# The middle and low parts of split q and k move from VectorE to ScalarE and GpSimd

## The edit

For every half but the two of the first batch, VectorE only takes the remainder. ScalarE casts it to the middle part in a step of its own (`KM`, `QM`), and GpSimd subtracts that for the low part. The remainder of q is written to a tile of its own (`WTfirst`, free by then), that of k stays in `rest`. The new steps have places in the list, and `STK` stands behind them.

```diff
--- before.py
+++ after.py
@@ -119,11 +119,11 @@
            ([("UST", 0, i - 1)] if i else [])]
     ub = steps("UB", 0, NI)
     fill[0] = (sel[1:3] + [("LV", 1, 0)] + sel[3:5] + [("XN", 1, 0)] + sel[5:] +
-               [("XT", 1, 0), ("CT", 1, 0), ("KP", 1, 0), ("QP", 1, 0), ("STK", 1, 0)] +
-               [("KA", 1, 0), ("CM", 0, 0), ("SELB", LOW - 1, 0), ("SELB", LOW - 1, 1)])
+               [("XT", 1, 0), ("CT", 1, 0), ("KP", 1, 0), ("QP", 1, 0)] +
+               [("KA", 1, 0), ("KM", 1, 0), ("QM", 1, 0), ("STK", 1, 0), ("CM", 0, 0), ("SELB", LOW - 1, 0), ("SELB", LOW - 1, 1)])
     fill[1] = (weave(steps("DTR", 0, 2) + ub, [("VM", 0, 0), ("C1", 0, 0)] + steps("VP", 1, 2)) +
                ust[:6] + [("MP", 0, 0)])
-    fill[2] = ust[6:] + [("KP", 1, 1), ("QP", 1, 1), ("KB", 1, 0)] + steps("BASE", 0, NT)
+    fill[2] = ust[6:] + [("KP", 1, 1), ("QP", 1, 1), ("KB", 1, 0)] + steps("BASE", 0, NT)[:2] + [("KM", 1, 1), ("QM", 1, 1)] + steps("BASE", 0, NT)[2:]
     fill[3] = ([("STK", 1, 1)] + steps("UT", 0, 4) + [("XL", 2, 0), ("XL", 3, 0), ("CM", 1, 0), ("VM", 1, 0)] +
                [("LX", 2, 0), ("LX", 3, 0), ("LV", 2, 0), ("XN", 2, 0)])
     fill[0] = weave(fill[0], dst[12:14])
@@ -139,14 +139,15 @@
         out = [("OT", p, 0)] + steps("OP", p, NT)
         if more:
             first[n] = [("CT", x, 0)] + f2
-            project = [("XT", x, 0), ("KP", x, 0), ("QP", x, 0), ("STK", x, 0)]
+            project = [("XT", x, 0), ("KP", x, 0), ("QP", x, 0)]
             fill[n] = ((out + project if b == 1 else project + out) +
+                       [("KM", x, 0), ("QM", x, 0), ("STK", x, 0)] +
                        [("LV", p + 3, 0), ("YN", p, 0), ("MP", b, 0), ("KA", x, 0)])
             if b == 1:
                 fill[n] = weave(fill[n], late)
             fill[n + 1] = (steps("VP", x, 2) + steps("BASE", b, NT) +
                            [("KP", x, 1), ("QP", x, 1)] + (steps("DB", 0, 4) if b == 1 else []) +
-                           [("YT", p, 0), ("XN", x + 1, 0)][:1 + (x + 1 < NB)])
+                           [("YT", p, 0), ("XN", x + 1, 0)][:1 + (x + 1 < NB)] + [("KM", x, 1), ("QM", x, 1)])
             fill[n + 2] = [("STK", x, 1), f1[:NI // 2], ("KB", x, 0), f1[NI // 2:]]
             fill[n + 3] = [("CM", x, 0)] + steps("F2", p, NT)[:NT // 2] + [("VM", x, 0)]
         else:
@@ -320,6 +321,7 @@
         sm_filled, max_done = sem("sm_filled"), sem("max_done")
         q_split, k_split = sem("q_split"), sem("k_split")
         q_rounded, k_rounded = sem("q_rounded"), sem("k_rounded")
+        q_mid, k_mid = sem("q_mid"), sem("k_mid")
         xn_ready, var_ready, std_ready = sem("xn_ready"), sem("var_ready"), sem("std_ready")
         base_ready, y_based, up_staged = sem("base_ready"), sem("y_based"), sem("up_staged")
         keys_read, keys_summed = sem("keys_read"), sem("keys_summed")
@@ -371,6 +373,12 @@
             else:
                 eng.wait_ge(stack_loaded[b][2 * (q // 2)],
                             16 * (2 * len(TERMS) + 1 + (2 if b < 2 else 0)))
+        def rest_of(name, b, i):
+            return (WTfirst[:, :, :, :].rearrange("p w c n -> p (w c n)")
+                    if name == "QP" and 2 * b + i > 1 else rest[:, :])
 
         def load_first_q(eng, rows_of):
 
@@ -625,6 +633,13 @@
                         pool.wait_ge(xn_ready, xn_turn[("XT", b)] + 1)
                     xt = X[:, NT * b + i, :]
                     pool.tensor_tensor(xt, xt, rows[:, 1, :], ALU.add).then_inc(rows_added, 1)
+                elif name in ("KM", "QM"):
+                    parts, whole, mid, split = ((qp, "QP", q_mid, q_split) if name == "QM" else
+                                                (kp, "KP", k_mid, k_split))
+                    pool.wait_ge(mid, 2 * b + i - 1)
+                    pool.tensor_tensor(parts[:, 2, :], rest_of(whole, b, i), parts[:, 1, :],
+                                       ALU.subtract).then_inc(split, 1)
                 elif name == "C1":
 
                     wait_filled(pool, "SEL", LOW - 2, 1, 0)
@@ -743,6 +758,11 @@
                     wait_filled(act, name, b, i, 0)
                     act.activation(parts[:, 0, :], bank(name, b, i, 0)[:, :], ACT.Identity,
                                    bias=bias).then_inc(rounded, 1)
+                elif name in ("KM", "QM"):
+                    parts, whole, mid = (qp, "QP", q_mid) if name == "QM" else (kp, "KP", k_mid)
+                    wait_drained(act, whole, b, i, 0)
+                    act.copy(parts[:, 1, :], rest_of(whole, b, i)).then_inc(mid, 1)
                 elif name == "MP":
                     if b >= 2:
                         act.wait_ge(base_ready, NT * (b - 1))
@@ -863,15 +883,19 @@
 
                     parts, split, rounded = ((qp, q_split, q_rounded) if name == "QP" else
                                              (kp, k_split, k_rounded))
-                    dve.wait_ge(rounded, 2 * b + i + 1)
+                    n, remainder = 2 * b + i, rest_of(name, b, i)
+                    if n > 0:
+                        dve.wait_ge(split, n)
+                    dve.wait_ge(rounded, n + 1)
                     drain(dve.scalar_tensor_tensor(
-                        out=rest[:, :], in0=bank(name, b, i, 0)[:, :], scalar=bias_of(name, b, i),
+                        out=remainder, in0=bank(name, b, i, 0)[:, :], scalar=bias_of(name, b, i),
                         in1=parts[:, 0, :], op0=ALU.add, op1=ALU.subtract), name, b, i, 0)
-                    wait_drained(dve, name, b, i, 0)
-                    link(dve.tensor_copy(parts[:, 1, :], rest[:, :]))
-                    dve.tensor_tensor(parts[:, 2, :], rest[:, :], parts[:, 1, :],
-                                      ALU.subtract).then_inc(split, 1)
-                    dve.wait_ge(split, 2 * b + i + 1)
+                    if n < 2:
+                        wait_drained(dve, name, b, i, 0)
+                        link(dve.tensor_copy(parts[:, 1, :], remainder))
+                        dve.tensor_tensor(parts[:, 2, :], remainder, parts[:, 1, :],
+                                          ALU.subtract).then_inc(split, 1)
+                        dve.wait_ge(split, n + 1)
                 elif name == "VP":
 
                     if b >= 2:
```

## What the kernel has to compute

```python
q = (_layernorm(x) @ Wq.T + bq)          # per batch: 512 x 256, 16 heads of 16
k = (ctx @ Wk.T + bk)                    # only the first 512 keys pass the causal mask
v = (ctx @ Wv.T + bv)
attn = softmax(where(causal, neg_inf, q @ k.T * scale))
x = x + tanh(g_xattn) * ((attn @ v) @ Wo.T + bo)
h = butterfly(_layernorm(x) @ W_exp + b_exp, up)
x = x + tanh(g_ffn) * (butterfly(gelu(h + up_bias), down) @ W_con + b_con + down_bias)
```

## Where the time went without the edit

| | before |
|---|---|
| median of 3 executions | 481.0 us (480.63 to 482.9) |
| profiled execution | 481.05 us, its span 479.3 us |
| granted TensorE clock, mean | 0.893 |
| busy: TensorE, VectorE, ScalarE, GpSimd | 400.1, 284.1, 205.3, 183.0 us |
| chain that ended last, by engine | PE 55%, DVE 25%, ACT 7%, issue 4% |
| busy in 100 to 140 us: PE, DVE, ACT, POOL | 31.67, 32.04, 25.77, 15.85 us |
| busy in 180 to 220 us: PE, DVE, ACT, POOL | 34.15, 31.96, 17.96, 22.34 us |
| casts and subtractions of batches 1 to 3 on that chain, pieces of 0.6 us or more | 13, in sum 11.8 us (0.61+0.78+0.61+1.10, 1.17+1.10+0.84+1.11, 1.11+0.86, 0.70, 0.70+1.11) |

### Its profile

How to read it: one execution, slowest core, us unless ns; L and a number is a source line. 1 busy time by engine, 2 the same in 40 slices (tenths; PEclk the granted TensorE clock), 3 DMA queues, 4 the chain that set the end, 5 groups by cost and what they waited for, 6 DMA issues and landing times.

```text
span 479.3 us, 6520 instructions
## 1 busy us (share of the span) xinstructions
PE 400.1 (83%) x2012; PEld 227.3 (47%) x2012; DVE 284.1 (59%) x980; ACT 205.3 (43%) x346; POOL 183.0 (38%) x317
## 2 busy tenths in 40 slices
PE   4658689678678898698999988889998798698897
PEld 2344354345234464353367554334675343257456
DVE  2738774867999867965464589853648743105001
ACT  4410331336845534355553344556335566422320
POOL 8699940515174379512421134431213312210200
PEclk9857755979887789779999999999999799799999
DMA  8934495390028205719100039740000000000001
GB/s 263 168 108 128 65 159 132 59 123 2 0 71 112 88 3 73 105 28 105 46 12 12 25 57 121 91 45 1 24 23 4 0 1 1 2 11 12 22 2 44
DMA packets 30431, 28.13 MB, mean 59 GB/s; under 512 B 6706, under 2 KB 29688, under 8 KB 30268
## 3 DMA queue, kind: packets, MB, share of 16 engines
q1 hardware_dynamic: 29084, 26.60, 31.5%
q0 software_dynamic: 768, 0.59, 0.6%
q10 hardware_dynamic: 544, 0.52, 0.4%
HBM read 12.62 MB, written 2.10 MB: 31 GB/s over the span
## 4 chain that ended last, share of the span: by engine, by line
PE 55%; DVE 25%; ACT 7%; issue 4%; DMA 3%; SPq 3%; POOL 2%; ACTq 0%; DVEq 0%; POOLq 0%
PE ps_misc L1264 12%; PE ps_misc L1254 12%; DVE ps_sm L918 6%; PE ps_oacc L1227 5%; PE ps_st L1207 5%; PE ps_sm L1183 5%; PE ps_misc L1077 3%; PE ps_misc L1048 3%; PE ps_misc L1141 3%; PE ps_misc L1244 3%; ACT probs L759 2%; DVE rest L867 2%; ACT L759 2%; SPq L504 2%; PE ps_misc L1088 1%
## 5 line engine op out<-in xcount | busy, mean ns | idle before, releaser
L918 DVE CUSTOM_DVE_ANT_0 ps_sm<-ps_sm,tri 128x384 f32<-128x384 f32 (+3 forms) x256 | 120.1, 514 | 59.2 <-PE ps_sm L1183 58.3
L644 POOL TENSOR_SCALAR_AFFINE_SELECT probs<-probs 128x256 f32<-128x256 f32 (+1 forms) x160 | 60.5, 383 | 234.4 <-ACT probs L759 231.5
L759 ACT ACTIVATE probs<-ps_st 128x512 f32<-128x512 f32 x160 | 90.2, 597 | 85.2 <-PE ps_st L1207 83.9
L1183 PE MATMUL ps_sm<-stack 97*128 97x384 bf16 (+3 forms) x256 | 66.5, 326 | 12.1 <-DVE rowmax L918 7.0
L1207 PE MATMUL ps_st<-stack 100*128 100x512 bf16 (+3 forms) x256 | 62.9, 325 | 14.3 <-ACT probs L759 9.4
L1254 PE MATMUL ps_misc<-xnT,Wu 128*128 128x512 f32 x128 | 58.2, 600 | 4.0 <-ACT hT L776 3.4
L1264 PE MATMUL ps_misc<-Wd,hT 128*128 128x256 f32 x256 | 58.9, 386 | 0.8 <-ACT hT L776 0.8
L1264 PEld LDWEIGHTS ps_misc<-Wd,hT 128*128 128x128 f32 x256 | 48.7, 193 | 10.0 <-issue 1.7
L1227 PE MATMUL ps_oacc<-probs,Vs 128*32 128x256 f32 (+3 forms) x512 | 49.9, 489 | 1.9 <-POOL probs L644 1.5
L1183 PEld LDWEIGHTS ps_sm<-stack 97*128 97x128 bf16 x256 | 23.9, 103 | 53.3 <-issue 21.4
L984 DVE TENSOR_TENSOR ob<-ps_misc,X 128x256 f32<-128x256 f32 x16 | 6.8, 424 | 63.7 <-PE ps_misc L1264 63.7
(11 more groups left out here) (144 smaller groups left out, 575.7 us busy)
## 6 DMA issues: line engine op xcount, KB each, us to landing
stack<-kp SPq DMA_DIRECT2D x42, 128.0 KB
stack<-qp SPq DMA_DIRECT2D x42, 128.0 KB
ctxA<-in_ctx_dram SPq DMA_DIRECT2D x8, 512.0 KB, 6.9
X<-in_x_dram SPq DMA_DIRECT2D x4, 512.0 KB, 4.6
out_dram<-ob SPq DMA_DIRECT2D x16, 128.0 KB, 1.7
Wu<-in_L_ffn_W_exp_dram SPq DMA_DIRECT2D x1, 1024.0 KB, 8.9
Wd<-in_L_ffn_W_con_dram SPq DMA_DIRECT2D x1, 1024.0 KB, 10.4
stack<-kp SPq DMA_DIRECT2D x12, 64.0 KB, 2.6
```

The source lines that it names most:

```text
L644: pool.affine_select(out=v, in_=v, compare_op=ALU.is_ge, fill=0.0, base=0, pattern=[[0, nblk], [1, P]], channel_multiplier=-1).then_inc(ma ...
L759: act.activation(probs[:, T * (n % P_RING):T * (n % P_RING) + T], ST[n % ST_RING][:, :], ACT.Exp, scale=SCALE).then_inc(exp_done, 1)
L918: ins = dve.tensor_tensor_reduce(out=SM[n % SM_RING][:, at:at + w], in0=SM[n % SM_RING][:, at:at + w], in1=tri[:, T - w:T], scale=1.0, sca ...
L1183: ins = pe.matmul(SM[n % SM_RING][:, at:at + w], Qs[b % 2][0:KROWS + 1, hh, P * qt:P * qt + P], Ks[b % 2][0:KROWS + 1, hh, 0:w], start=Tru ...
```

## Forecast, written ahead of the run

VectorE was taken to bound the stretch from about 85 to 306 us. Of 11.8 us of moved work on the chain of waits, half, 6 us, was counted as gain, with nothing changed afterwards: 475 us, range 469 to 481.

## Measured

The edit cost 1.0% of the run time.

The changed kernel is slower: 485.6 us median of five executions (484.74 to 486.76), beside 480.98 us for the kernel before (480.63 to 482.9). The ratio is 1.0105, interval 1.0075 to 1.0135. The profiled execution took 486.76 us, the slowest of the five, so differences of the two profiles overstate the loss; its span is 485.0 us, its mean granted clock 0.898 (0.893 before).

A forecast was written before the change was run, and what follows sets the result against it.

The forecast's parts named there:

- The step that failed: Between about 85 and 306 us, ScalarE's twelve copies (about 7 us) and GpSimd's twelve subtractions (about 15 us) fit idle time.
- The warning: GpSimd waits for ScalarE's copies and delays masks; each of six pairs costs TensorE about 2.5 us net; 485 us, slower 0.15.
- half of 11.8 us: Thirteen moved split pieces on the chain of waits sum to 11.8 us; half, 6 us, was counted as gain.
- 14.8 us: VectorE time removed by moving cast and subtraction of twelve q and k splits, by the medians: 14.8 us.

## Afterwards

### Why the prediction was wrong

The prediction was 475 us, range 469 to 481; the kernel took 485.6 us where 480.98 us was measured before.

**The main cause.** The change makes the parts of split q and k ready later, and ScalarE must wait for them before it can start the next half. The order is: the remainder on VectorE, then a cast in ScalarE's queue, then a subtraction in GpSimd's queue; when the low part is done the stack copies are issued, and the single tiles `kp` and `qp` are free only when the copies have read them. In the first halves of batches 2 and 3 the copies started 8.1 us later in the profile (184.33 to 192.46 us, 281.81 to 289.89 us); 4.8 and 5.9 us of this the kernel was already late when these splits began, 3.3 and 2.2 us are the split's own. The next rounding of k waited 6.2 and 4.5 us for the copies, with exponentials behind it on ScalarE and TensorE idle up to 4.7 us. When that rounding waited for the six k copies alone and no longer for the six q copies behind them, with everything else of the change in place, the kernel took 480.09 us (ratio 0.9985, interval 0.9939 to 1.0030, against 1.0105, 1.0075 to 1.0135): as far as the intervals can tell, the net loss goes with that wait. In the profile of that run the stage around the first wait is 3.8 us shorter than in the changed kernel (29.66 against 33.46 us), 1.6 us of it because one projection ran at a higher granted clock (1.96 us at 1.00 against 3.60 us at 0.54); the stage with the second is 1.5 us shorter (22.26 against 23.76 us). The same narrower wait in the kernel before gave a ratio of 1.0026 (0.9983 to 1.0068), nothing.

**The step that failed** is the half sentence that ScalarE and GpSimd "have idle time, and the stacks that use the parts are read much later". It looked at the readers of the stacks and forgot the writers of the parts. The copy that fills a stack is also a reader of `kp` and `qp`, and the next half writes these soon after (the two halves of k of batch 2 were rounded at 181.23 and 199.23 us before, 18 us apart). The profile before had the sign: in batch 2 ScalarE's rounding of k already waited 2.5 us for a stack copy, so there no slack was left.

**The warning named the right time and the wrong way.** It said that GpSimd's queue delays masks until the kernel takes 485 us. That the time came out was luck. TensorE's products with the values waited for masks 1.5 us in sum before and 1.5 us after, as the last number of their group shows in both pages:

```profile
L1227 PE MATMUL ps_oacc<-probs,Vs 128*32 128x256 f32 (+3 forms) x512 | 49.9, 489 | 1.9 <-POOL probs L644 1.5
```

```profile
L1251 PE MATMUL ps_oacc<-probs,Vs 128*32 128x256 f32 (+3 forms) x512 | 49.2, 483 | 1.9 <-POOL probs L659 1.5
```

With all twelve subtractions taken from GpSimd to VectorE the kernel still took 485.52 us. GpSimd's queue did delay two other things: the low parts (in batch 2 the subtraction for k began 1.9 us after the cast was done) and rows that VectorE adds.

**A second, smaller cost is in the second half of batch 1.** Between the row maxima of the attention groups 3 and 5 (of 16, counted from 0) the profile lost 5.65 us. GpSimd's two subtractions stood there between rows that VectorE's additions needed; VectorE waited 3.1 us for them, and TensorE 4.83 us for the maximum behind the additions. With that half alone put back on VectorE the kernel took 484.22 us, 1.4 us less, with intervals of the ratios that overlap. With the first halves of batches 2 and 3 back it took 481.95 us, and with this half back as well 479.22 us (ratios 1.0010, 0.9979 to 1.0041, and 0.9944, 0.9915 to 0.9974). So this half costs about 1 to 3 us. The part of the 5.65 us that lies between groups 4 and 5 (27.20 against 24.11 us) is not shown to be the change's: the kernel before with nothing but the narrower wait took 26.30 us there.

**What was right, and how much it was worth.** VectorE did hold up TensorE, and VectorE's share of the chain that ended last fell from 25% to 13%. But TensorE's wait for maxima did not shrink: that of the weight loads fell from 18.6 to 12.8 us, and that of the matmuls themselves rose from 7.0 to 12.3 us, 4.83 us of it in the second half of batch 1. The gain was put at half of 11.8 us, 6 us. With three of the moved halves (the second of batch 1, the first of batches 2 and 3) back on VectorE and the other three still moved, the kernel took 479.22 us, ratio 0.9944 (0.9915 to 0.9974), 0.56% or 2.7 us; with all six moved and the wait narrowed, there was no measurable gain. The term was too large even without the wait, since VectorE did not keep what it was given. The casts and subtractions fell from 22.4 to 4.6 us of its time (sums of their groups), 17.8 us, where the medians had promised 14.8 us, but its busy time only from 284.1 to 274.5 us, 9.6 us. Part of the difference is in one group, the normalization. VectorE's groups by form (busy us, mean ns, idle before), of the kernel before:

```profile
L858 DVE TENSOR_SCALAR xn<-X,mv,r 128x256 f32<-128x256 f32 x32 | 13.3, 477 | 0.2
```

Of the kernel after:

```profile
L878 DVE TENSOR_SCALAR xn<-X,mv,r 128x256 f32<-128x256 f32 x32 | 17.0, 592 | 0.2
```

Of the run with the subtractions on VectorE:

```profile
L871 DVE TENSOR_SCALAR xn<-X,mv,r 128x256 f32<-128x256 f32 x32 | 13.4, 478 | 0.2
```

The same 32 instructions took 3.7 us more with the subtractions on GpSimd, and not when GpSimd had none of them. In the other runs with subtractions on GpSimd they took 15.9 us (all twelve, the wait narrowed), 17.0 us (ten), 14.8 us (eight) and 14.6 us (six). The remaining 4.5 us are spread over smaller groups, and their cause is open.

### What to carry to other kernels

Before a piece of work moves to an idle engine, list everyone who waits for its result, and the transfer that reads it too: with one buffer, a result that is late for nobody who uses it can still be late for the one who writes the buffer next. A short wait for a buffer in the profile before means that at this place its slack is spent. Two tiles that are released by one count of transfers are released by the later one; a count of its own for the first can give the time back without any work moved. And whether an engine was relieved is read from all the rows that wait for it: here the weight loads waited less and the matmuls more.

### What the runs showed of the hardware

Normalization on VectorE took longer while GpSimd ran TENSOR_TENSOR instructions beside it. The timeline of the kernel before, at the normalization of batch 3 (start, length, instruction):

```profile
190.43 1.26 POOL L580 TENSOR_TENSOR pool_tmp<-ctxA 128x512 f32<-128x512 f32 x1
191.77 0.73 POOL L583 TENSOR_TENSOR keys_sum<-pool_tmp 128x256 f32<-128x256 f32 x1
192.76 1.38 DVE L858 TENSOR_SCALAR xn<-X,mv,r 128x256 f32<-128x256 f32 x4
```

And of the kernel after, at the same place:

```profile
194.53 0.74 POOL L621 TENSOR_TENSOR Wd<-down_c,ob 128x256 f32<-128x256 f32 x1
194.71 3.58 DVE L878 TENSOR_SCALAR xn<-X,mv,r 128x256 f32<-128x256 f32 x4
195.24 0.77 POOL L622 TENSOR_TENSOR Wd<-Wd,ob 128x256 f32<-128x256 f32 x1
196.08 1.26 POOL L588 TENSOR_TENSOR pool_tmp<-ctxA 128x512 f32<-128x512 f32 x1
197.42 0.72 POOL L591 TENSOR_TENSOR keys_sum<-pool_tmp 128x256 f32<-128x256 f32 x1
```

Before, GpSimd was done with the key sums when the four normalizations began; only masks ran beside them (0.76 us from 193.21 us), and they took 1.38 us. In the kernel after they began 1.95 us later and the key sums 5.65 us later, behind two subtractions of the split in GpSimd's queue, so they overlapped, and the normalizations took 3.58 us. The Trainium skill, page "SBUF — State Buffer", section "Who interferes with whom", says that VectorE and GpSimd share one pair of SBUF ports, which one holds while the other waits. The trace agrees in direction: 3.58 us against 1.38 us for these four instructions. The maxima, which VectorE reads from PSUM, did not slow down: 120.1 us before and 120.1 us after, and one that ran beside a subtraction of GpSimd took 0.69 us, where the mean of its form is 0.70 us:

```profile
145.04 1.33 POOL L641 TENSOR_TENSOR qp<-WTfirst,qp 128x512 bf16<-128x512 f32 x1
145.28 0.69 DVE L942 CUSTOM_DVE_ANT_0 ps_sm<-ps_sm,tri 128x512 f32<-128x512 f32 x1
```

After the 4.70 us that TensorE stood idle at 204 us, the next projection of q took 3.60 us; in the run with the narrower wait the same four matmuls took 1.96 us at 206.81 us, after 2.54 us of idle time. The granted clock was 0.54 over 209.2 to 212.8 us in the first and 1.00 over 206 to 210 us in the second, so the first ran mostly at the lower of the two levels (1.2 of 2.4 GHz). The kernel before had a slow projection at that place too, 3.75 us at 202.44 us, at a granted clock of 0.50 and after only 2.33 us of idle time. So the idle time just before does not alone decide it, and whether the longer wait of the changed kernel cost the clock as well is open.
